# Where two small steps of the layer norms run: adding epsilon and negating the mean on VectorE or on GpSimd

### What is the reference?

```python
def _layernorm(x, axis=-1, eps=1e-05):
    m = jnp.mean(x, axis=axis, keepdims=True)
    v = jnp.var(x, axis=axis, keepdims=True)
    return (x - m) / jnp.sqrt(v + eps)

# x (16, 512, 128): 16 graphs of 512 nodes; adj (16, 512, 512)
def _L0_gnn_ref(x, adj, mask, weight, ...):         # 5 layers
    for l in range(weight.shape[0]):
        m = jnp.einsum('bnd,de->bne', h, weight[l])
        agg = jnp.einsum('bij,bid->bjd', A, m)
        h = _gru_cell(agg, h, w_ih, w_hh, b_ih, b_hh)
    return h * mask[..., None]

def _L0_ffn_ref(x, gate_w, ...):                    # 16 experts, the best 2 of each row
    ...
    y = x + moe
    mu = jnp.mean(y, axis=-1, keepdims=True)
    var = jnp.var(y, axis=-1, keepdims=True)
    return (y - mu) / jnp.sqrt(var + EPS) * gamma + beta

x = x + _L0_gnn_ref(_layernorm(x), adj, ...)
x = x + _L0_ffn_ref(_layernorm(x), ...)
```

### What does the change do?

The negation and the addition are taken out of VectorE's program and put into GpSimd's, ahead of the power. VectorE signals GpSimd after its last aggregate. GpSimd's power waits for the addition, and its product for the negation and the power. The two statistics tiles are guarded by waits of VectorE on its own aggregates.

```diff
             def rstd_of(i, summed, norm, powered, ready):

                 pool.wait_ge(summed, i + 1)
+                pool.tensor_scalar(norm[:, :, 1], norm[:, :, 1], EPS, None, ALU.add).then_inc(powered, 1)
+                pool.tensor_scalar(norm[:, :, 0], norm[:, :, 0], -1.0, None, ALU.mult).then_inc(powered, 1)
+                pool.wait_ge(powered, 3 * i + 1)
                 pool.tensor_tensor(norm[:, :, 1], norm[:, :, 1], exponent[:, :], ALU.pow).then_inc(powered, 1)
-                pool.wait_ge(powered, i + 1)
+                pool.wait_ge(powered, 3 * i + 3)
                 pool.tensor_tensor(norm[:, :, 0], norm[:, :, 0], norm[:, :, 1], ALU.mult).then_inc(ready, 1)
...
-            def stats(stat, i, ready):
-
+            def stats(stat, i, ready, read):
+
+                if i:
+                    v.wait_ge(read, i)
                 for c in range(C):
                     v.bn_stats(stat[:, c, :], x1[:, bass.ds(i * C + c, 1), :]).then_inc(ready, 1)
...
                 for c in range(C):
                     last = v.bn_aggr(norm[:, c, :], stat[:, c, :])
-                last.then_inc(aggr_ready, 1)
-                v.wait_ge(aggr_ready, i + 1)
-                v.tensor_scalar(norm[:, :, 0], norm[:, :, 0], -1.0, None, ALU.mult)
-                v.tensor_scalar(norm[:, :, 1], norm[:, :, 1], EPS, None, ALU.add).then_inc(ready, 1)
+                last.then_inc(ready, 1)
...
                 if now:
                     v.wait_ge(y_ready, b + 1)
+                    if b:
+                        v.wait_ge(norm3_ready, b)
                     for c in range(C):
                         last = v.bn_stats(stat2[:, c, :], ps_y[q][:, c * D:(c + 1) * D])
                     last.then_inc(y_stats, 1)
                     v.wait_ge(y_stats, b + 1)
                     for c in range(C):
                         last = v.bn_aggr(norm3[q][:, c, :], stat2[:, c, :])
-                    last.then_inc(y_aggr, 1)
+                    last.then_inc(norm3_ready, 1)
                 if before:
                     v.wait_ge(scaled_ready, b - 1)
                     v.wait_ge(x_beta_ready, b - 1)
                     v.tensor_tensor(final[r], final[r], x_beta[r], ALU.add).then_inc(final_ready, 1)
-                if now:
-                    v.wait_ge(y_aggr, b + 1)
-                    v.tensor_scalar(norm3[q][:, :, 0], norm3[q][:, :, 0], -1.0, None, ALU.mult)
-                    v.tensor_scalar(norm3[q][:, :, 1], norm3[q][:, :, 1], EPS, None, ALU.add).then_inc(norm3_ready, 1)
```

More of the change, by code:

```diff
@@ L207, in build @@
         ht_hi_ready, ht_lo_ready = sem("ht_hi_ready"), sem("ht_lo_ready")
-        stat1_ready, aggr1_ready, norm1_ready, rstd1_ready, xn_ready = (sem(n) for n in ("stat1_ready", "aggr1_ready", "norm1_ready", "rstd1_ready", "xn_ready"))
+        stat1_ready, norm1_ready, rstd1_ready, xn_ready = (sem(n) for n in ("stat1_ready", "norm1_ready", "rstd1_ready", "xn_ready"))
         prep_t_done, h_copied = sem("prep_t_done"), sem("h_copied")
         power1_ready, power2_ready, power3_ready = (sem(f"power{i}_ready") for i in (1, 2, 3))
-        x1_ready, stat2_ready, aggr2_ready, norm2_ready, rstd2_ready = (sem(n) for n in ("x1_ready", "stat2_ready", "aggr2_ready", "norm2_ready", "rstd2_ready"))
+        x1_ready, stat2_ready, norm2_ready, rstd2_ready = (sem(n) for n in ("x1_ready", "stat2_ready", "norm2_ready", "rstd2_ready"))
         payload_ready, post_t_done, xfT_ready, logits_done = (sem(n) for n in ("payload_ready", "post_t_done", "xfT_ready", "logits_done"))
@@ L225, in build @@
         loaded_y = [sem(f"loaded_y{q}") for q in range(RING)]
-        xf_ready, y_ready, y_stats, y_aggr, norm3_ready, rstd3_ready = (sem(n) for n in ("xf_ready", "y_ready", "y_stats", "y_aggr", "norm3_ready", "rstd3_ready"))
+        xf_ready, y_ready, y_stats, norm3_ready, rstd3_ready = (sem(n) for n in ("xf_ready", "y_ready", "y_stats", "norm3_ready", "rstd3_ready"))
         x_beta_ready, yn_ready, scaled_ready, final_ready = (sem(n) for n in ("x_beta_ready", "yn_ready", "scaled_ready", "final_ready"))
@@ L951, in make_edges, with moments @@
                 return v.tensor_scalar(edges[s][:, chunks, :], adj_raw[s][:, chunks, :], 0.0, None, ALU.not_equal)
-            def stats(stat, i, ready):
+            def stats(stat, i, ready, read):
+                if i:
+                    v.wait_ge(read, i)
                 for c in range(C):
                     v.bn_stats(stat[:, c, :], x1[:, bass.ds(i * C + c, 1), :]).then_inc(ready, 1)
-            def moments(stat, norm, stat_ready, aggr_ready, ready, i):
+            def moments(stat, norm, stat_ready, ready, i):
                 v.wait_ge(stat_ready, (i + 1) * C)
@@ L962, in moments @@
                     last = v.bn_aggr(norm[:, c, :], stat[:, c, :])
-                last.then_inc(aggr_ready, 1)
-                v.wait_ge(aggr_ready, i + 1)
-                v.tensor_scalar(norm[:, :, 0], norm[:, :, 0], -1.0, None, ALU.mult)
-                v.tensor_scalar(norm[:, :, 1], norm[:, :, 1], EPS, None, ALU.add).then_inc(ready, 1)
+                last.then_inc(ready, 1)
             def prep_stats(g, s):
-                stats(stat1, post_index(g, s), stat1_ready)
+                stats(stat1, post_index(g, s), stat1_ready, norm1_ready)
             def prep_moments(g, s):
-                moments(stat1, norm1[s], stat1_ready, aggr1_ready, norm1_ready, post_index(g, s))
+                moments(stat1, norm1[s], stat1_ready, norm1_ready, post_index(g, s))
             def post_stats(g, s):
@@ L976, in post_stats @@
                 v.wait_ge(x1_ready, i + 1)
-                stats(stat2, i, stat2_ready)
+                stats(stat2, i, stat2_ready, norm2_ready)
             def post_moments(g, s):
-                moments(stat2, norm2[s], stat2_ready, aggr2_ready, norm2_ready, post_index(g, s))
+                moments(stat2, norm2[s], stat2_ready, norm2_ready, post_index(g, s))
             def prepared(g, s, i):
```

### Where does the old version spend its time?

How to read it: one execution, slowest core, us unless ns; L and a number is a source line. 1 busy time by engine, 2 the same in 40 slices (tenths; PEclk the granted TensorE clock), 3 DMA queues, 4 the chain that set the end, 5 groups by cost and what they waited for, 6 DMA issues and landing times.

```text
span 882.4 us, 16011 instructions
## 1 busy us (share of the span) xinstructions
PE 819.0 (93%) x4642; PEld 676.6 (77%) x4642; DVE 732.8 (83%) x2309; ACT 546.6 (62%) x1096; POOL 501.7 (57%) x506
## 2 busy tenths in 40 slices
PE   6999999999999999999999999959979999995972
PEld 4777887887787787787887888748969999994420
DVE  5789989989989999999998988958847777774797
ACT  5676765776675685685776675534424444444584
POOL 3365338328426535635644733825777777776696
PEclk9999999999999999999999999969989999998997
DMA  9425102201300300300210100122344333321773
GB/s 295 131 72 167 48 4 62 80 1 37 108 1 31 114 1 25 120 1 22 83 42 13 34 5 6 43 54 75 101 113 110 101 108 102 82 71 40 226 215 107
DMA packets 77215, 67.40 MB, mean 76 GB/s; under 512 B 8834, under 2 KB 63022, under 8 KB 77133
## 3 DMA queue, kind: packets, MB, share of 16 engines
q1 hardware_dynamic: 68272, 49.39, 19.9%
q0 software_dynamic: 8704, 16.93, 5.4%
q10 hardware_dynamic: 156, 0.07, 0.0%
HBM read 44.07 MB, written 23.28 MB: 76 GB/s over the span
## 4 chain that ended last, share of the span: by engine, by line
PE 77%; DVE 12%; SPq 4%; DMA 2%; POOL 2%; issue 2%; ACT 1%; POOLq 0%; ACTq 0%; DVEq 0%
PE bank L556 10%; PE bank L558 10%; PE bank L557 10%; PE bank L586 8%; PE bank L583 8%; PE bank L775 4%; PE bank L603 4%; PE bank L739 3%; PE bank L727 2%; PE bank L658 2%; PE bank L645 2%; PE bank L659 2%; DVE norm L1262 2%; SPq L344 2%; PE bank L747 2%
## 5 line engine op out<-in xcount | busy, mean ns | idle before, releaser
L455 POOL TENSOR_TENSOR halves<-h,halves 128x512 fp32r<-128x512 f32 x80 | 103.8, 1297 | 201.9 <-ACT halves L799 201.5
L470 POOL DMA_INDIRECT dispatched<-payload,slots x128 | 130.1, 1016 | 34.2 <-issue 34.2
L851 ACT ACTIVATE r_sb<-bank,bias_rz 128x512 f32<-128x512 f32 x80 | 54.7, 684 | 112.7 <-PE bank L558 112.7
L907 ACT ACTIVATE adj_raw<-bank 128x512 f32<-128x512 f32 x72 | 43.0, 597 | 106.6 <-PE bank L730 103.9
L799 ACT ACTIVATE halves<-bank 128x256 fp32r<-128x256 f32 (+1 forms) x188 | 93.0, 516 | 8.6 <-PE bank L747 8.0
L556 PE MATMUL bank<-halves,w_hh_hi 128*128 128x512 f32 x240 | 95.2, 397 | 1.4 <-POOL halves L455 1.4
L558 PE MATMUL bank<-halves,w_hh_hi 128*128 128x512 f32 x240 | 95.0, 396 | 0.0
L557 PE MATMUL bank<-halves,w_hh_lo 128*128 128x512 f32 x240 | 94.8, 395 | 0.0
L583 PE MATMUL bank<-edges_all,halves 128*128 128x512 f32 x320 | 89.6, 402 | 0.0
L867 ACT ACTIVATE n_sb<-t_sb,cols 128x256 f32<-128x256 f32 x160 | 72.6, 502 | 25.9 <-DVE t_sb L1153 25.3
L586 PE MATMUL bank<-edges_all,halves 128*128 128x512 f32 x320 | 87.0, 394 | 0.8 <-DVE halves L1148 0.8
(11 more groups left out here) (211 smaller groups left out, 2404.3 us busy)
## 6 DMA issues: line engine op xcount, KB each, us to landing
adj_raw<-in_adj SPq DMA_DIRECT2D x16, 1024.0 KB, 5.3
edges_all<-result SPq DMA_DIRECT2D x32, 256.0 KB, 3.3
adj_raw<-dispatched SPq DMA_DIRECT2D x120, 65.0 KB, 1.9
payload<-in_L_ffn_w SPq DMA_DIRECT2D x8, 512.0 KB, 3.9
out_x<-adj_raw SPq DMA_DIRECT2D x16, 256.0 KB, 2.2
dispatched<-payload,slots POOLq DMA_INDIRECT x128
h<-dispatched SPq DMA_DIRECT2D x24, 65.0 KB, 2.0
dispatched<-pad SPq DMA_DIRECT2D x17, 65.0 KB
```

Of the source, the lines that this page charges most:

```text
L455: pool.tensor_tensor(h_lo[s], h[s][:, :], h_hi[s].bitcast(FP32), ALU.subtract).then_inc(h_lo_ready, 1)
L470: pool.indirect_dma_start(out=dispatched[:, :], out_offset=bass.IndirectOffsetOnAxis(ap=slots[s][:, n:n + 1], axis=0), in_=payload[s][:, n ...
```

### How long did it take before?

| | before |
|---|---|
| device time, median of 3 | 881.69 us (881.24 to 883.71) |
| profiled execution: its own time, its span | 884.42 us, 882.4 us |
| TensorE (PE) busy | 819.0 us, 93% |
| VectorE (DVE) busy | 732.8 us, 83% |
| ScalarE (ACT) busy | 546.6 us, 62% |
| GpSimd (POOL) busy | 501.7 us, 57% |

### What happened to the run time?

Change in run time: +1.8%.

The changed kernel takes 898.76 us (896.9 to 899.86) beside 882.70 us for the kernel before (881.24 to 884.39), each the median of four runs: a ratio of 1.0176, 95% interval 1.0151 to 1.0201, or 16.1 us slower. Its profiled execution has a span of 898.0 us against 882.4. VectorE's busy time fell from 732.8 to 711.1 us, GpSimd's rose from 501.7 to 541.0 us.

The account below looks back on a forecast made before the run. TensorE was taken to bound the layers' steps, GpSimd the last stage: a batch of 3.60 - 0.17 + 0.38, about 3.8 us, adds about 3 us over 15 batches, giving 884.7 us, between 881.5 and 889.

Parts of the forecast that it names:

- nothing was counted for the layer norms between the layers' steps: Layers' steps: 32 of the 48 norms cost nothing; some 0.3 us moved for each should stay behind the matmuls.
- The full TensorE: Layers' steps: TensorE busy 379.57 of 380.00 us, so work moved between VectorE and GpSimd should stay behind its matmuls.
- the mechanism: Last stage: GpSimd sets the pace, its loop has no room; a 3.60 us batch grows to about 3.8 us.
- GpSimd's waiting: Last stage: GpSimd waits 0.17 us a batch for VectorE's small operations; the move frees that.
- The term for the two operations: Last stage: two added four-column GpSimd operations, 0.15 to 0.20 us each, bring 0.35 to 0.40 us a batch.
- a costlier form: Small operations on GpSimd could take a costlier form, adding some 3 us more to the kernel.
- VectorE's 1.23 us negation: Last stage: held by GpSimd's x_beta, not working; taking it off VectorE frees only 0.17 us.
- The way to the faster side: Last stage: VectorE's final add moves off x_beta; a batch falls by up to 0.33 us, kernel near 877 us.
- a GpSimd without gaps leaves the add no free place: Last stage, against the faster case: an always busy GpSimd leaves VectorE's final add no free place; no size given.

### Why was the prediction wrong?

**The main cause.** Adding epsilon and negating the mean on GpSimd puts two operations into two chains without room: GpSimd's own loop in the last stage, which sets its pace, and the way from the second layer norm's statistics to ScalarE, which in program order serves TensorE's next step only after it. With the last stage alone changed the kernel took 890.56 us against 882.63, with the second layer norm alone 890.34: 7.9 and 7.7 us, together 15.6 of the 16.1 us lost. With both operations left on VectorE and only put ahead of its final add in the last stage, it took 875.79 us, so neither the earlier release of GpSimd nor VectorE's new order is what slows the last stage.

**The step that failed: nothing was counted for the layer norms between the layers' steps.** They turned out to cost about as much as the last stage. The prediction took TensorE's 379.57 busy us in 380.00 and GpSimd's half-idle program as room for some 0.3 us a norm. The second norm had none, on ScalarE: in the kernel before it already waited 4.3 us in 7 places for GpSimd's product, and everything it owes TensorE in the next step comes after that in its program. At the place read in the timelines, the way from the aggregates to the product grew from 2.14 to 3.79 us, and TensorE's way from its last gate matmul into the aggregation by 0.52 us, and by 0.48 in the step before; over the layers ScalarE's waits grew to 22.0 us in 14 places. With the second norm alone moved, 72 steps of the layers took 507.38 us for 500.16, so 7.2 us were lost there, beside 7.7 measured in the whole kernel. GpSimd's load had no part in it: two idle operations of the same size behind the product left the kernel at 882.39 us against 882.63. The full TensorE was a chain kept exactly fed, not a reserve.

**The last stage: the mechanism was right, its size too small.** The prediction held that GpSimd sets the pace and that its loop would grow, and it did. It priced the two added operations at 0.38 us, took 0.17 us of GpSimd's waiting off the 3.60 us of a batch, and so reached 3.8 us a batch and 3 us in all; measured are 4.11 us a batch and, with the last stage alone changed, 7.9 us. The term for the two operations was mis-sized: priced by a product's 0.15 to 0.20 us each, they take 0.51 us from the addition's start to the power's even where nothing runs over them (828.84 to 829.35, in the first batch of the stage of the changed kernel), 0.31 for the addition and 0.20 for the negation. That is 0.13 us a batch, or some 2 us; the prediction had named a costlier form as a risk of some 3 us. Of GpSimd's waiting, 0.08 us remain between x_beta's end and the next addition, so 0.09 us come off and not 0.17. That makes 3.60 + 0.51 - 0.09 = 4.02. The last 0.09 us come from VectorE's operations running over GpSimd's: the prediction left what they cost as it was, but they fell on other operations. Before, the power took 0.37 us longer under the gamma multiply (1.39 against 1.02 at its quickest in the stage) and x_beta 0.54 under the final add (1.80 against 1.26), 0.91 in all; after, the negation loses 0.51 and the product 0.48, or 0.99.

**VectorE's 1.23 us negation: right.** The prediction read it as held by GpSimd's x_beta and not working, so that taking it off would free little by itself. With VectorE's two operations put ahead of the final add, the negation showed 0.55 us and ended, like before, with x_beta: 839.80 and 839.78 us. In the changed kernel, without it, only 0.09 us of GpSimd's waiting went away.

**The way to the faster side: half right.** As its strongest case for a faster kernel the prediction had VectorE's final add move off x_beta, for up to 0.33 us less a batch. The add did leave x_beta, which fell to 1.26 us in the changed kernel. But, as the prediction held against it, a GpSimd without gaps leaves the add no free place: it came down on the product, 0.68 us for 0.20. The gain is real where GpSimd has no new work: with VectorE's two operations kept and put ahead of the final add, a batch took 3.06 us and the kernel 6.8 us less.

**How far a shared port explains it.** The Trainium skill, page "SBUF — State Buffer", section "SBUF: two separate sides", says that VectorE and GpSimd share a port pair as an exclusive lock: a GpSimd operation, or one of VectorE with two SBUF inputs or in a two-port mode, whichever starts first, holds it for the whole instruction. The trace agrees for the four-column negation and product (0.74 and 0.68 us, each ending 0.05 to 0.09 us behind VectorE's operation) and for VectorE's small negation, which ended with x_beta. It agrees less for the power: with two of VectorE's operations over it, it lost 0.37 us, no more than with one. Nor does it fit for x_beta in the kernel before, which started 0.02 us ahead of the final add (840.66 and 840.68) and still took 0.54 us longer, while the add did not.

**What stays open.** No run split the 1.65 us that the second norm's way grew by, at the place read, between the operations' own 0.50 us and what VectorE's operations add to the later power and product, 0.61 and 0.69 us (0.15 came back ahead of them); the timeline gives the durations, not the proof of their cause. The first norm was not run alone; 16.1 - 15.6 = 0.5 us, within the uncertainty, is left for it, and the layers' 72 steps were no longer with both norms moved (506.71 us) than with the second alone (507.38).

### What carries over to other kernels?

Before moving small operations to the engine that looks idler, read who waits for their result and what that engine still owes others in program order: here two operations of 0.23 us ahead of a release, in a norm done 16 times, cost 7.7 us, and behind it nothing that could be measured. Price a small operation by its start-to-start time in a chain, and add the length of whatever large operation of the other engine will fall on it. Where a small operation shows a time far above its size, look first at its place: putting two of VectorE's ahead of a large one was worth 6.8 us without moving any work between engines.

### What did the runs show of the hardware that was not expected?

- A GpSimd operation on four columns, 0.20 to 0.23 us alone, took 0.68 to 0.74 us under one large VectorE operation, and 1.02 us in the layers, where VectorE's half-tile multiplies and adds followed each other over it.
- The power on four columns took 1.01 to 1.04 us alone. In the batches of the last stage it took 1.39 us under one VectorE operation that had started 0.16 us ahead of it, and the same 1.39 us when a second followed, so in this loop the power was the cheapest place for VectorE's large operations. It is not so everywhere: in the last batch of the changed kernel, where the final add started 0.02 us ahead of the power (890.46 and 890.48), it took 1.57 us, and in the layers, where VectorE's half-tile subtractions started 0.02 us ahead of it (250.37 and 250.39), 1.62 us.
- TensorE showed 377.15 busy us in 380 in the slower kernel and 379.57 in the faster one: 0.6% less busy time where 1.3% fewer matmuls fell into the stretch (1866 for 1891), so the busy share showed only half of the slowing.
